# Rotary products of an attention stage moved to VectorE, read from the PSUM banks

### What does this kernel compute?

```python
def apply_rope(x):
    ...
    x1, x2 = (x[..., ::2], x[..., 1::2])
    out = jnp.stack([x1 * cos - x2 * sin, x1 * sin + x2 * cos], axis=-1)
    return out.reshape(x.shape)
...
q = heads(x @ Wq.T + bq)
k = heads(x @ Wk.T + bk)
v = heads(x @ Wv.T + bv)
g = jax.nn.sigmoid(heads(x @ Wg.T + bg))
q = jax.nn.elu(apply_rope(q)) + 1.0
k = jax.nn.elu(apply_rope(k)) + 1.0
...
S = S + jnp.einsum('bhtd,bhte->bhde', ki, vi)      # per chunk of 64 tokens
Z = Z + ki.sum(axis=2)
num = jnp.einsum('bhtd,bhde->bhte', qi, S)
den = jnp.einsum('bhtd,bhd->bht', qi, Z)[..., None] + 1e-06
out = gi * num / den
```

### What does the change do?

VectorE forms all four products of a tile, straight from the two banks; its second product of each bank marks the bank as drained. The copies into `qk` and GpSimd's products are gone. The query's part stands ahead of `attend` in VectorE's order, the key's right behind it and ahead of `attT_lo`; they stood behind `attend` and behind `attT_lo`.

```diff
@@ -383,7 +383,6 @@
         soft = after.take("soft", [P, 4, TT])
         coef = after.take("coef", [P, 2, TT, E])
         before, after = over(16384)
-        qk = before.take("qk", [P, 2 * D])
         rot_a = before.take("rot_a", [P, 2 * D])
         rot_b = before.take("rot_b", [P, 2 * D])
         feat = before.take("feat", [P, 2 * D])
@@ -470,7 +469,6 @@
         xlo_ready = sem("xlo_ready")
         filled = [sem(f"filled{i}") for i in range(RING)]
         drained = [sem(f"drained{i}") for i in range(RING)]
-        rot_a_ready = sem("rot_a_ready")
         rot_b_ready = sem("rot_b_ready")
         rotated = sem("rotated")
         neg_ready = sem("neg_ready")
@@ -740,24 +738,6 @@
                 pool.tensor_tensor(xT_lo[:, t % 2, :, :], xT_raw[:, t % 2, :, :],
                                    xT_hi[:, t % 2, :, :].bitcast(F32), ALU.subtract).then_inc(xlo_ready, 1)
 
-            def rotate(b, t):
-
-                sin = ropes[:, 1, t, :].rearrange("p (two i) -> p two i", two=2).unsqueeze(1)\
-                    .to_broadcast([P, H, 2, DK // 2])
-                for i, item in enumerate((PQ, PK)):
-                    k, _, done = slot(b, t, item)
-                    pool.wait_ge(drained[k], done)
-                    if not (tile_no(b, t) == 1):
-                        need(pool, feat_ready, 2 * (tile_no(b, t) - 1) - 1 + i)
-                    q4 = qk[:, bass.ts(i, D)].rearrange("p (h two i) -> p h two i", i=DK // 2, two=2)
-                    b4 = rot_b[:, bass.ts(i, D)].rearrange("p (h two i) -> p h two i", i=DK // 2, two=2)
-                    pool.tensor_tensor(b4, q4[:, :, ::-1, :], sin, ALU.mult).then_inc(rot_b_ready, 1)
-                    if i == 0:
-                        pool.tensor_tensor(rot_a[:, 0:D].rearrange("p (h i) -> p h i", i=DK),
-                                           qk[:, 0:D].rearrange("p (h i) -> p h i", i=DK),
-                                           ropes[:, 0, t, :].unsqueeze(1).to_broadcast([P, H, DK]), ALU.mult)\
-                            .then_inc(rot_a_ready, 1)
-
             def residual(b, t):
                 if t == 0:
                     pool.wait_ge(x_loaded, b * 16 + 16)
@@ -814,15 +794,12 @@
             for t in range(2):
                 split(0, t)
             pool.wait_ge(consts_loaded, CONSTS)
-            rotate(0, 0)
             for b in range(B):
                 for t in range(TT):
                     which, odd_tile = divmod(t, 2)
                     residual(b, t)
                     if b and odd_tile:
                         scale_weights(b - 1, which)
-                    if has_next(b, t):
-                        rotate(*following(b, t))
                     if exists(*ahead(b, t, 2)):
                         split(*ahead(b, t, 2))
                 if 0 < b < B - 1:
@@ -885,16 +862,6 @@
                     act.wait_ge(w_loaded[i][c], 16)
                     act.activation(w_hi[i][:, c, :], staging[i % 3][:, c, :], ACT.Copy).then_inc(w_hi_ready, 1)
 
-            def qk_out(b, t, item):
-                k, _, done = slot(b, t, item)
-                act.wait_ge(filled[k], done)
-
-                if not (tile_no(b, t) == 1):
-                    need(act, rot_b_ready, 2 * (tile_no(b, t) - 1) - (1 if item == PQ else 0))
-                    need(act, rot_a_ready, 2 * (tile_no(b, t) - 1) - (1 if item == PQ else 0))
-                act.activation(qk[:, bass.ts((PQ, PK).index(item), D)], ring[k][:, :], ACT.Copy)\
-                    .then_inc(drained[k], 1)
-
             def v_out(b, t):
                 k, _, done = slot(b, t, PV)
                 act.wait_ge(filled[k], done)
@@ -1000,8 +967,6 @@
                 qT_out(b, t)
                 if b and t == 1:
                     channel_rows(b - 1, 0)
-                if has_next(b, t):
-                    qk_out(*following(b, t), PQ)
 
             def up_high(n):
                 act.wait_ge(up_loaded[n % 2], 16 * (n // 2 + 1))
@@ -1099,8 +1064,6 @@
             load_xT(0, 2)
             for i in range(3):
                 weight_hi(i)
-            qk_out(0, 0, PQ)
-            qk_out(0, 0, PK)
             weight_hi(3)
             v_out(0, 0)
             exponential(0, 0)
@@ -1120,8 +1083,6 @@
                         quantised(b - 1, 0, 1)
                     if expert and t == 3:
                         channel_rows(b - 1, 1)
-                    if more:
-                        qk_out(*following(b, t), PK)
                     if expert and t == 2:
                         scales_row(b - 1, 0)
                         transposed_out(b - 1, 0, 1)
@@ -1272,15 +1233,19 @@
 
                 half = bass.ts(i, D)
                 n = 2 * (tile_no(b, t) - 1) + i + 1
+                k, _, done = slot(b, t, (PQ, PK)[i])
+                dve.wait_ge(filled[k], done)
+                swapped = ring[k][:, :].rearrange("p (h two i) -> p h two i", i=DK // 2, two=2)[:, :, ::-1, :]
+                sin = ropes[:, 1, t, :].rearrange("p (two i) -> p two i", two=2).unsqueeze(1)\
+                    .to_broadcast([P, H, 2, DK // 2])
+                dve.tensor_tensor(rot_b[:, half].rearrange("p (h two i) -> p h two i", i=DK // 2, two=2),
+                                  swapped, sin, ALU.mult).then_inc(rot_b_ready, 1)
+                dve.tensor_tensor(rot_a[:, half].rearrange("p (h i) -> p h i", i=DK),
+                                  ring[k][:, :].rearrange("p (h i) -> p h i", i=DK),
+                                  ropes[:, 0, t, :].unsqueeze(1).to_broadcast([P, H, DK]), ALU.mult)\
+                    .then_inc(drained[k], 1)
                 need(dve, rot_b_ready, n)
-                if i:
-                    k, _, done = slot(b, t, PK)
-                    dve.wait_ge(drained[k], done)
-                    dve.tensor_tensor(rot_a[:, half].rearrange("p (h i) -> p h i", i=DK),
-                                      qk[:, half].rearrange("p (h i) -> p h i", i=DK),
-                                      ropes[:, 0, t, :].unsqueeze(1).to_broadcast([P, H, DK]), ALU.mult)\
-                        .then_inc(rot_a_ready, 1)
-                need(dve, rot_a_ready, n)
+                dve.wait_ge(drained[k], done)
                 dve.tensor_tensor(rot_a[:, half], rot_a[:, half], rot_b[:, half], ALU.add).then_inc(rotated, 1)
 
             def features(b, t, i):
@@ -1648,8 +1613,9 @@
                 if expert and t == 3:
                     scale_tokens(b - 1, 1)
                     quantise(b - 1, 1, 0)
+                rotated_sum(*following(b, t), 0)
                 attend(b, t)
-                rotated_sum(*following(b, t), 0)
+                rotated_sum(*following(b, t), 1)
                 if expert and odd_tile:
                     row_scale(b - 1, which, 1)
                 if (b, t) == (B - 1, TT - 2):
@@ -1659,7 +1625,6 @@
                 attT_lo(b, t)
                 if expert and t == 3:
                     round_rows(b - 1, 1, 1)
-                rotated_sum(*following(b, t), 1)
                 if expert and t == 2:
                     activated(b - 1)
                     channel_top(b - 1, 1)
```

### Where does the old version spend its time?

The page is one execution under the profiler, slowest core; times in us unless marked ns, Lnnn a source line. Parts: engine busy times, 40 slices in busy tenths (PEclk is TensorE's granted clock), DMA queues, the critical chain, the costliest instruction groups (busy, mean ns, idle before and its releaser), DMA issues.

```text
span 1081.6 us, 13309 instructions
## 1 busy us (share of the span) xinstructions
PE 982.5 (91%) x4864; PEld 788.5 (73%) x4864; DVE 759.0 (70%) x1129; ACT 458.0 (42%) x672; POOL 455.7 (42%) x274
## 2 busy tenths in 40 slices
PE   4899989888988998888998999999979899999995
PEld 3677767666766776666787788878767787788884
DVE  5656786779687869778657767666777657767556
ACT  5422455544554464443525343353344524343421
POOL 3133252345243515555436444455345535444440
PEclk9999999999999998898999999999999999999999
DMA  9412110120013021432122324123222421213201
GB/s 321 156 59 88 50 40 11 49 88 30 10 50 127 20 74 59 156 112 93 56 84 86 104 72 158 65 74 131 73 73 76 151 73 63 84 46 139 73 13 39
DMA packets 44496, 90.01 MB, mean 83 GB/s; under 512 B 3088, under 2 KB 14224, under 8 KB 44432
## 3 DMA queue, kind: packets, MB, share of 16 engines
q1 hardware_dynamic: 35888, 84.44, 22.5%
q10 hardware_dynamic: 8544, 4.73, 1.5%
HBM read 79.72 MB, written 9.44 MB: 82 GB/s over the span
## 4 chain that ended last, share of the span: by engine, by line
PE 52%; DVE 15%; issue 12%; POOL 10%; ACT 9%; DMA 1%; SPq 1%; ACTq 0%; DVEq 0%; POOLq 0%
PE ring L220 7%; PE ring L222 6%; PE ring L221 6%; PE s_ps L220 6%; PE s_ps L222 6%; PE s_ps L221 6%; PE s_ps L1989 4%; POOL hid L794 2%; POOL scaled_x L778 2%; PE ring L1947 2%; DVE swish L1567 1%; POOL scaled_w L770 1%; PE s_ps L1856 1%; PE n_ps L220 1%; PE n_ps L222 1%
## 5 line engine op out<-in xcount | busy, mean ns | idle before, releaser
L782 POOL TENSOR_TENSOR up_lo<-up_raw,up_hi 128x1280 fp32r<-128x1280 f32 x44 | 131.6, 2991 | 100.7 <-ACT up_hi L1012 100.7
L794 POOL TENSOR_TENSOR hid<-hid 128x512 f32<-128x512 f32 x44 | 57.9, 1317 | 224.0 <-DVE hid L1573 224.0
L1077 ACT ACTIVATE swish<-s_ps 128x512 f32<-128x512 f32 x88 | 52.1, 591 | 225.4 <-PE s_ps L1989 224.4
L220 PE MATMUL ring<-w_hi,xT_hi 128*128 128x512 f32 x256 | 104.9, 410 | 11.8 <-DVE w_lo L1249 11.8
L1567 DVE TENSOR_TENSOR swish<-swish,weightT_odd 128x512 f32<-128x512 f32 x44 | 51.5, 1171 | 87.8 <-ACT swish L1077 87.7
L1567 DVE TENSOR_TENSOR swish<-swish,weightT_even 128x512 f32<-128x512 f32 x44 | 54.9, 1248 | 82.9 <-ACT swish L1077 82.7
L221 PE MATMUL ring<-w_hi,xT_lo 128*128 128x512 f32 x256 | 103.7, 405 | 0.0
L222 PE MATMUL ring<-w_lo,xT_hi 128*128 128x512 f32 x256 | 103.4, 404 | 0.0
L787 POOL TENSOR_TENSOR down_lo<-down_raw,down_hi 128x640 fp32r<-128x640 f32 x44 | 82.1, 1867 | 9.8 <-ACT down_hi L1021 9.8
L740 POOL TENSOR_TENSOR xT_lo<-xT_raw,xT_hi 128x512 fp32r<-128x512 f32 x16 | 20.3, 1273 | 143.8 <-ACT xT_hi L876 143.8
L220 PE MATMUL s_ps<-fT_hi_even,up_hi 128*128 128x512 f32 x176 | 69.8, 396 | 2.9 <-ACT swish L1077 2.9
(11 more groups left out here) (276 smaller groups left out, 2593.5 us busy)
## 6 DMA issues: line engine op xcount, KB each, us to landing
up_raw<-in_stream_up SPq DMA_DIRECT2D x44, 640.0 KB, 4.3
down_raw<-in_stream_down SPq DMA_DIRECT2D x44, 320.0 KB, 3.0
x_tok<-in_x SPq DMA_DIRECT2D x4, 1024.0 KB, 5.5
w_raw<-in_w SPq DMA_DIRECT2D x4, 1024.0 KB, 5.3
scaled_w<-in_w1T SPq DMA_DIRECT2D x4, 1024.0 KB, 5.4
x_scratch<-scaled_x SPq DMA_DIRECT2D x8, 512.0 KB, 4.1
xT_raw<-in_xT ACTq DMA_DIRECT2D x14, 256.0 KB, 2.8
x_even<-x_scratch SPq DMA_DIRECT2D x3, 1024.0 KB, 7.4
```

Source lines behind the costliest of these rows:

```text
L220: pe.matmul(out, lhs_hi, rhs_hi, start=start, stop=False)
L782: pool.tensor_tensor(up_lo[:, n % 2, :], up_raw[:, n % 2, :], up_hi[:, n % 2, :].bitcast(F32), ALU.subtract).then_inc(up_lo_ready, 1)
L794: pool.tensor_tensor(hid[:, 2, :], hid[:, 0, :], hid[:, 1, :], ALU.add).then_inc(sum_ready, 1)
L1077: act.activation(swish[:, choice, :], h_ps[0][:, :], ACT.Silu).then_inc(swish_ready, 1)
```

### What were the times without the change?

| | |
|---|---|
| median of 3 runs | 1,084.28 us (1,081.29 to 1,086.88) |
| the profiled execution | 1,083.38 us, span 1,081.6 us |
| busy: TensorE / VectorE / ScalarE / GpSimd | 982.5 / 759.0 / 458.0 / 455.7 us |
| stretch 260 to 310 us: the same | 46.69 / 35.31 / 25.92 / 15.78 us |
| stretch 310 to 360 us: the same | 42.29 / 41.88 / 25.29 / 22.85 us |
| one product of 128x512: VectorE (L1279) / GpSimd (L754) | 0.68 / 1.28 us |
| one copy of 128x512 on ScalarE (L895) | 0.60 us |

### What was expected?

TensorE, busy 982.5 of 1,081.6 us, was taken as the bound, VectorE nearly as full in the attention part. Expert batches 12 us less 2, batch 0 +2, some 3 absorbed: about +9 us, 1,093 us, range 1,082 to 1,102.

### Did it help?

New time over old: 1.0084, so slower.

The changed kernel takes 1,093.15 us (median of 5 runs, 1,091.81 to 1,095.32), against 1,084.28 us before. The ratio is 1.0084, 95% interval [1.0058, 1.0110].

A forecast was written before the change was run, and what follows sets the result against it.

The forecast's parts named there:

- the three expert batches were to lose 10 us: Expert batches, attention part: 3 x (-1.3 + 2.3 + 1 + 2) = 12 us, less 2 us as the last tile rotates nothing.
- VectorE is nearly as full as TensorE in the attention part: First 400 us: VectorE nearly as full as TensorE, so its added 2.05 us per tile must be read tile by tile.
- The held key's bank: Expert batches: key's bank drained later; second tile's transposes wait about 2.3 us, third tile's value projection about 1 us.
- Tile 4 loses 2 us: Fourth expert tile: transposes wait 1.3 us longer, gate's projection about 2.3 us for the key's bank; 2 us in the sum.
- Tile 1 of an expert batch gains 1.3 us: First tile of three batches: VectorE no longer waits 2.49 us for GpSimd's cosine product; about -1.3 us each.
- Batch 0 loses 2 us: Batch 0: the column maxima hold up the attention division in some tiles, about +2 us.
- About 3 us is absorbed: No place named: some 3 us of the summed loss is absorbed.
- The strongest other side: Attention tiles: without GpSimd's stretching and with earlier exponentials, gains about equal bank losses; 1,081 us; within 0.5% had chance 0.18.

### Why the prediction had the right time and not all the right reasons

The forecast was 1,093 us (range 1,082 to 1,102), the measured time 1,093.15 us against 1,084.28 us before. That is partly luck, since two terms of its sum were far off and cancelled: the three expert batches were to lose 10 us and lost 4.9 us, and 3 us were to be absorbed where 1.6 us were added.

**The main cause of the 9.1 us.** VectorE reads query and key straight from their PSUM banks, so it has to come to them early, ahead of work that TensorE waits for, and it keeps the banks longer than ScalarE's copies did. With the same four products on VectorE but ScalarE's copies and the old order put back, the kernel took 1,083.27 us, no more than before (ratio 0.9971, interval 0.9951 to 0.9991). So the loss is not the 33 us of work moved to VectorE. The kernels in between give the steps, each worked out as the difference of two ratios (to the kernel before) times 1,085 us:

| step | us | total against before |
|---|---|---|
| all four products on VectorE from ScalarE's copies, GpSimd still forming three that nobody reads | +12.6 | +12.6 |
| GpSimd's products left out | -15.7 | -3.1 |
| order: query's part ahead of the attention division, key's ahead of the low half of the transposed attention | +8.2 | +5.1 |
| query straight from its bank | +0.9 | +6.0 |
| key straight from its bank | +3.1 | +9.1 |

Each ratio is uncertain by about 2 to 3 us, so the steps of 12.6, 15.7 and 8.2 us are clear of it in sign and that of 0.9 us is not. The 8.2 us of the order are also partly the clock's: among executions at a mean granted clock of 0.971 or 0.972 the step is about 5 us, an estimate from thirteen executions, of the two kernels with both copies and of the kernel before beside them. It shows in TensorE's waits: with both copies in place, 11.6 us of its waits for the division and the low half vanished when the old order came back. The key's 3.1 us lies within the intervals too, but holding its bank 0.69 us longer, with no work added, made the changed kernel 5.8 us slower (1,100.37 us), and that difference is clear.

The traces place the two parts, counted from the residual sum that ends the first tile. Batch 0 loses 3.1 us in the changed kernel, the same with both copies, and nothing with copies and old order: that part is the order. The expert batches lose 4.9 us in the changed kernel, gain 0.2 us with the key's copy alone and 2.7 us with both copies, at the same early order: that part is the held banks. So both are shown; how the 9.1 us divide between them is not, as the medians give most of it to the order and the traces most of it to the banks.

**VectorE is nearly as full as TensorE in the attention part.** Right for a stretch with a fourth tile (41.88 against 42.29 of 50 us), but not throughout (35.31 against 46.69 us from 260 to 310 us), and part of VectorE's busy time was time in which GpSimd blocked it. When GpSimd formed three unread products per tile again, VectorE's busy time rose from 769.6 to 794.1 us and the time from 1,083.27 to 1,098.67 us: there was not room enough on VectorE for both the added work and the stretching.

**The held key's bank stalls the transposes of tile 2 by about 2.3 us and the value's projection of tile 3 by about 1 us.** The places were right. TensorE's new waits were 1.27 us and 1.57 us; the tiles ended 0.8 us and 1.5 us later. Tile 2 was over-sized, because the rounding of the tokens ahead of its division shrank from 3.86 us to 1.66 us when GpSimd went quiet.

**Tile 4 loses 2 us, its gate's projection waiting for the key's bank.** Wrong, and this is the step that failed. It was the value's projection that waited, 2.36 us, and for the query's bank. But the tile lost nothing (its end moved by -0.4, -0.5 and 0.0 us in the three batches), since four rounding operations took 1.14 us instead of 3.98 us and TensorE's old wait of 1.92 us for the quantised tokens vanished. The forecast counted the 2.05 us of VectorE's added work there and left out the 2.84 us that GpSimd gave back.

**Tile 1 of an expert batch gains 1.3 us, as nothing waits for GpSimd's cosine product.** Right in direction in two batches (1.2 and 0.75 us), while the third lost 0.9 us, for which no cause is shown. In the changed kernel no sum waits for GpSimd.

**Batch 0 loses 2 us, its division held up behind the column maxima.** Right in kind, and 3.1 us in size. With the query's products behind the division in that batch alone its two tiles lost 0.75 us each instead of 1.5 us, and the rest turned into a wait for the query's bank. The whole took 1,091.76 us, which is not clear of the changed kernel.

**About 3 us is absorbed.** Only a guess. In the trace another 1.6 us appears behind the attention part; its cause stays open. With both copies and the early order it was 2.2 us, but the three other kernels with the early order (key's copy alone, key's bank held longer, query behind the division in batch 0) show -0.3 to 0.2 us, so neither the order nor the held banks account for it.

**The strongest other side, that VectorE is freed of GpSimd's stretching and the time stays at 1,081 us.** The mechanism was the largest saving of all, 15.7 us, and it was read from one row (1.70 instead of 0.68 us for a sum). Priced over every line that ran beside GpSimd's products it would have been at least the 14.3 us that the rounding line gave back. It did not win, because the early order and the held banks together cost 12.2 us by the table, and the order was in the forecast only as a late division in a few tiles. The 15.7 us were measured on a kernel whose products read the copies, and in three of its tiles GpSimd stretched these products too (1.77 instead of 0.68 us); what GpSimd's silence is worth to the changed kernel, which reads the banks, was not measured.

What stays open: the two moves of the order were not separated in the expert batches, and the old order was not tried there without the copies, so the steps of the table hold for the sequence in which they are listed. In the second expert tile the key's part has to stand ahead of the low half of the transposed attention (`attT_lo`), since the transposes that feed it need the key's bank; no such need is seen for the query's part ahead of the division.

### What carries over to other kernels?

Moving an elementwise product from GpSimd to VectorE can be free even where VectorE looks full: count what GpSimd's operations add to VectorE's durations beside them, line by line, before counting the added work. Dropping a copy out of a PSUM bank is a different change from moving the work: the consumer's place in its own order then decides when the bank comes free, so list which later item needs each bank, and keep a cheap copy (0.60 us on an engine with idle time here) where the consumer is late. When a forecast and a result agree, undo one part at a time before believing the reasons.

### What was not expected of the hardware?

GpSimd's operations hold up VectorE's single-input operations until they end: rounding a 128x512 tile took 0.48 us free and up to 1.52 us beside rotary products of 1.3 us, and a 128x4 operation beside a scaling of weights of 6.61 us took 2.13 us and ended 0.03 us after it. Three products per tile on GpSimd, read by nobody, cost 15.7 us of 1,083 us. VectorE's products straight from the banks were steady, 0.678 to 0.696 us over all 64, and no slower than from the copies (0.68 us). From the copies, with both inputs in SBUF, six such products beside GpSimd's took 1.76 to 1.78 us. The Trainium skill ("SBUF — State Buffer", section "Who interferes with whom") holds that a VectorE instruction with at most one SBUF input outside the two-port modes does not contend with GpSimd; the products from the banks have one, and the trace shows none of them stretched, but only three of the 64 ran beside GpSimd, and each of these had started first, so no run here tests it.
